# Fourteen weight means in other stages, and two attention-value groups ahead of two weight splits

## What was changed

The tensors, the tiles and their count stay the same. The value stage takes 2 means in each of its first 28 steps, where it took 2 and 3 in turn. One mean follows every fourth step of the Q/K stage, and one each the attention-value groups 14 to 19. The groups 12 and 13 go ahead of the splits of the tiles 48 and 49 on ACT and DVE; group 13 also issues a load of vscr.

```diff
@@ ring order @@
             ring_order.append(("M", nm))
             nm += 1
-    VB_MEANS = [(2, 3)[b % 2] if b < 28 else 1 for b in range(32)]
+        if s % 4 == 3:
+            ring_order.append(("M", nm))
+            nm += 1
+    VB_MEANS = [2 if b < 28 else 1 for b in range(32)]
...
     ring_order += [("W", 48), ("W", 49)]
+    for j in range(6):
+        ring_order.append(("M", nm))
+        nm += 1
     WO_MEANS = [(1 if u < 10 else 2) for u in range(32)]
@@ ACT, Q/K stage @@
                 mean(m)
                 m += 1
+            if s % 4 == 3:
+                mean(m)
+                m += 1
             if s >= 1:
@@ ACT, behind the value stage @@
         v_evict(31)
         v_spill(31)
+        av_slot(12)
         w_hi(48)
         for d in range(3):
             s_.wait_ge(vs_done[d], 16 * (11 if d < 2 else 10))
         vg_load(8)
+        av_slot(13)
         w_hi(49)
...
-        for j in range(NAVIN, AVX):
+        for j in range(NAVIN + 2, AVX):
             av_slot(j)
+            if j < 20:
+                mean(m)
+                m += 1
```

## What the kernel has to compute

```python
mod = (_silu(c) @ wmod).reshape(1, 6, 1, -1)          # sa, ca, ga, sb, cb, gb
h = _layernorm(x) * (1 + ca) + sa
q, k, v = h @ Wq.T, h @ Wk.T, h @ Wv.T                # 8192 x 2048 each, f32
att = softmax(einsum('bnqd,bnkd->bnqk', q * SCALE, k))    # per token, 32 x 32 heads
diff = att[:, :, :16, :16] - lam * att[:, :, 16:, 16:]
out = einsum('bnah,bhnd->bnad', diff, v)              # attention-value groups
out = out * rsqrt(mean(out * out) + EPS) * (1 - LAM_INIT)
x = x + ga * (out @ Wo.T + bo)

def weight_quant(w):
    scale = 1.0 / jnp.clip(jnp.mean(jnp.abs(w)), EPS)
    return jnp.clip(jnp.round(w * scale), -1.0, 1.0) / scale

h = _layernorm(x) * (1 + cb) + sb
inter = silu(bitlinear(h, w_gate)) * bitlinear(h, w_up)   # w_gate, w_up: 8192 x 2048
x = x + gb * h_bitlinear(inter, w_down)               # w_down: 2048 x 8192
```

## The kernel as it stood

| | |
|---|---|
| median of 3 runs | 3287.8 us (3286.93 to 3421.05) |
| profiled execution, its own time | 3300.79 us |
| its span, slowest core (core 0) | 3299.2 us; the cores 3262.6 to 3299.2 us |
| PE busy | 3071.5 us, 93% |
| DVE busy | 1805.1 us, 55% |
| ACT busy | 1322.9 us, 40% |
| DMA | 850.70 MB, mean 258 GB/s |
| means (line 790, ACT) | 192, 1979 ns each |
| Q/K stage, 179 to 857 us | PE busy 673.9 us of 678, DMA share 0.86 to 0.89 |
| value stage, 857 to 1250 us | PE busy 356.1 us of 393, DMA share 0.93 to 1.01 |
| attention-value groups, 1320 to 1373 us | PE busy 20.8 us of 53, DMA share 0.64 |

### Profiler output for the unedited kernel

One profiled execution on the slowest core, in us unless ns is written; L12 is line 12 of the kernel. 1 busy time (PEld: TensorE's weight loads), 2 busy tenths in 40 slices (PEclk: granted clock), 3 DMA queues, 4 the chain that ended last, 5 costly groups with the idle time before them and its releaser, 6 DMA issues.

```text
span 3299.2 us, 48253 instructions; the slowest of 8 cores (3262.6 to 3299.2 us)
## 1 busy us (share of the span) xinstructions
PE 3071.5 (93%) x18884; PEld 1778.7 (54%) x19068; DVE 1805.1 (55%) x1812; ACT 1322.9 (40%) x1238; POOL 152.9 (5%) x224
## 2 busy tenths in 40 slices
PE   6899999999899898699998899999999998989999
PEld 3234444444688777454443444444444443878888
DVE  4753232323132225654666876576666687988851
ACT  2343232323356553356776555554554502011100
POOL 0000000000000000000001110001001010000000
PEclk9889999999999899899999999999999999999999
DMA  9879597979999995658998888779979873775854
GB/s 315 264 250 304 184 309 230 305 235 304 266 279 307 290 285 177 194 204 291 312 317 279 302 258 285 261 233 302 297 250 297 257 271 102 262 240 197 275 179 145
DMA packets 192576, 850.70 MB, mean 258 GB/s; under 512 B 16480, under 2 KB 73824, under 8 KB 110816
## 3 DMA queue, kind: packets, MB, share of 16 engines
q1 hardware_dynamic: 97552, 680.06, 65.0%
q10 hardware_dynamic: 70800, 83.63, 9.0%
q0 software_dynamic: 24000, 83.90, 6.7%
HBM read 746.87 MB, written 100.66 MB: 257 GB/s over the span
## 4 chain that ended last, share of the span: by engine, by line
PE 64%; DMA 17%; DVE 7%; DVEq 4%; ACT 4%; issue 3%; ACTq 1%; SPq 0%; POOL 0%; POOLq 0%
PE PS L1158 20%; PE PS L1355 20%; PE PS L1417 7%; PE PS L1315 5%; PE PS L1198 4%; DMA AR<-wuP 4%; DMA AR<-wP 3%; PE PS L1365 3%; DMA AR<-kscr 2%; DMA AR<-wgP 2%; DMA AR<-wmP 2%; PE PS L1124 2%; DMA AR<-wdP 1%; DVEq L2016 1%; ACT AR L992 1%
## 5 line engine op out<-in xcount | busy, mean ns | idle before, releaser
L1355 PE MATMUL PS<-AR 128*128 128x512 bf16 x4010 | 903.2, 382 | 10.9 <-ACT AR L959 4.6
L1355 PEld LDWEIGHTS PS<-AR 128*128 128x128 bf16 (+1 forms) x4096 | 403.0, 98 | 539.0 <-issue 91.4
L1158 PE MATMUL PS<-AR 128*128 128x512 bf16 x3008 | 672.1, 383 | 16.1 <-ACT AR L864 9.1
L790 ACT ACTIVATE AR<-AR 128x2048 f32<-128x2048 f32 x192 | 379.4, 1979 | 388.2 <-DMA AR<-wgP 236.3
L1158 PEld LDWEIGHTS PS<-AR 128*128 128x128 bf16 x3072 | 302.5, 99 | 384.3 <-issue 28.7
L1417 PE MATMUL PS<-AR 128*128 128x256 bf16 x4096 | 462.9, 277 | 29.0 <-DVE AR L1942 16.9
L1516 DVE TENSOR_TENSOR AR<-AR 128x2048 bf16<-128x2048 f32 x80 | 184.9, 2313 | 535.1 <-ACT AR L785 534.9
L1417 PEld LDWEIGHTS PS<-AR 128*128 128x128 fp8e4 x4096 | 405.8, 99 | 85.5 <-issue 33.5
L992 ACT ACTIVATE AR<-AR,ppt 128x2048 int16<-128x2048 f32 x192 | 377.5, 1991 | 86.8 <-DMA AR<-wgP 39.9
L1198 PE MATMUL PS<-AR 128*128 128x256 bf16 x3072 | 353.8, 278 | 1.6 <-DVE AR L1516 1.6
L1315 PE MATMUL PS<-AR 128*128 128x512 bf16 x1502 | 336.6, 382 | 7.4 <-ACT AR L959 5.6
(11 more groups left out here) (170 smaller groups left out, 2207.5 us busy)
## 6 DMA issues: line engine op xcount, KB each, us to landing
AR<-wgP SPq DMA_DIRECT2D x128, 1024.0 KB, 10.1
AR<-wuP SPq DMA_DIRECT2D x128, 1024.0 KB, 11.3
AR<-wdP SPq DMA_DIRECT2D x128, 1024.0 KB, 10.2
AR<-wmP SPq DMA_DIRECT2D x96, 1024.0 KB, 11.5
AR<-wP SPq DMA_DIRECT2D x80, 1024.0 KB, 10.7
AR<-tD SPq DMA_DIRECT2D x64, 1024.0 KB, 6.1
AR<-uscr ACTq DMA_DIRECT2D x12, 2048.0 KB, 23.2
tD<-AR POOLq DMA_DIRECT2D x64, 256.0 KB, 9.5
```

Source lines behind the costliest of these rows:

```text
L790: s_.activation(sl, sl, AF.Abs, accum_out=redp[:, m:m + 1]).then_inc(mean_done, 1)
L1158: mm = t.matmul(bank, wt[:, ci * 128:(ci + 1) * 128], HH[:, half, q, ci, :], start=(k == 0), stop=(k == 47))
L1355: mm = t.matmul(bank[:, :], w[:, ci * 128:(ci + 1) * 128], H2Q[h][:, ci * 512:(ci + 1) * 512], start=(ci == 0), stop=(ci == 15))
```

## A guess before measuring

The prediction took the value stage to be bound by its loads, DMA 0.93 to 1.01 busy up to 1250 us. Its terms, -28 - 4 + 0 + 6 - 6 = -32 us, took 3287.8 to 3256 us, 8 times in 10 between 3232 and 3288 us.

## Measured

Faster: a run takes 0.64% less time than it did.

| | before | after |
|---|---|---|
| median | 3361.3 us (10 runs, 3286.93 to 3585.5) | 3274.05 us (10 runs, 3263.98 to 3682.82) |
| ratio, 95% interval | | 0.9936 (0.9914 to 0.9959) |
| span of the slowest core, profiled run | 3299.2 us | 3277.0 us |

Some runs of either kernel, with a lower granted clock on one die or both, are left out of the ratio; they are what lifts the median of before from 3287.8 us in its first three runs to 3361.3 us in ten. The ratio of 0.9936 is 21 us of 3287.8 us (13 to 28 us by the interval): the kernel is faster, clearly beyond its uncertainty and by less than 2%.

A forecast was written before the change was run, and what follows sets the result against it.

The forecast's parts named there:

- The value stage: Value stage, 857 to 1319 us: fourteen loads fewer save 28 us of TensorE read-back waits and about 4 us of clock dips.
- The first read-back wait: Start of the value stage: the first kscr wait mostly stays, as its read-back is issued there while the ring still loads.
- One part of the mechanism: Value stage: ACT, taking loads and means in fixed order, issues the Q/K read-back late behind late loads; no separate size.
- The Q/K stage: Projections of Q and K: eight more loads, 29 us of DMA, fit into roughly 85 us left over; cost 0.
- The attention-value groups: Stretch 1320 to 1373 us, DMA 0.64 busy: six added means cost +6 us, two groups brought ahead give -6 us.
- +6 us for six means: Attention-value groups: one mean of two hides in a 2.96 us gap; three of 2 us stay exposed on ACT.
- -6 us for two groups moved: Ahead of the splits: two groups fill the 6.4 us in which ACT waited for the vscr store.
- The rival named in the forecast: Attention-value groups turn DMA-bound: six means each wait 6 us, costing 36 us; about 3291 us, no gain; no own chance given.

## Afterwards

### Why the prediction was right in its direction and off in size

**The main cause.** The kernel is 21 us faster (ratio 0.9936, 0.9914 to 0.9959) because fourteen 1 MB loads fewer stand in the DMA-bound value stage, so that the read-back of the scratch tensors (kscr and vscr hold K and V of the projections until the attention needs them) lands sooner and TensorE waits less for it: by the mean of the cores 33.5 us of waiting for kscr became 13.6 us, 8.5 us for vscr became 0, and the stage fell from 456.3 to 422.7 us. With fourteen loads that nothing reads put back into the stage, and no work of ACT with them, it took 445.4 us, the waits were back at 26.4 and 4.3 us, and the kernel took as long as before (1.0004, 0.9977 to 1.003).

**The value stage, forecast -32 us (28 of waits, 4 of clock): right in the main, its size not settled better than 25 to 34 us.** It gave 33.6 us between the two profiles, but the profiled execution of before is a long one. Against the kernel that moved the two groups alone, which runs the same program up to the end of this stage (448.1 us), the stage gave 25.4 us with the whole change (422.7 us) and 27.9 us with the means moved alone (420.2 us). The waits for kscr and vscr fell by 28.4 us between the two profiles, but by 17.2 us from the kernel with the groups moved (30.8 us) to the whole change, so how the gain divides into waits and clock stays open. The first read-back wait was expected to stay, and did: on core 0 its load landed after 29.2 us before and 30.6 us after. The clock came back with the waits, from 0.91 to 0.98 granted in 1060 to 1150 us on core 0.

One part of the mechanism was off. The forecast had ACT issuing the read-back late behind late loads, and the change letting it issue sooner. The larger part is that the read-back itself lands sooner with less traffic beside it. Counted from the begin of the stage, by the mean of the cores, the read-back for the third of the four blocks of scores was issued 6.9 us sooner with the change and landed in 31.2 instead of 41.1 us; that for the second was issued no sooner (104.9 us, before 104.6 us) and landed in 26.9 instead of 31.1 us. With the fourteen loads put back and no work of ACT with them, the third was issued as with the change (190.9 and 190.4 us) but landed in 35.9 instead of 31.2 us, the fourth in 37.1 instead of 29.8 us, and the stage lost 22.7 us.

**The Q/K stage (projections of Q and K), forecast 0 for eight more loads: right.** The value stage began at 860.2 us with the means moved alone and at 860.1 us with the groups moved alone, which has none of the eight; the matmuls of this stage have no gap for loads to widen.

**The attention-value groups, forecast +6 us for six means and -6 us for two groups moved, together 0: this step failed.** The stretch from the end of the value stage to the first matmul of the output projection grew from 48.6 to 52.8 us. Each term alone came out near its size: with all fourteen means moved and the groups left where they were the stretch was 54.0 us, 5.4 us more than before, and with the groups moved alone 43.1 us, 5.5 us less. What failed is their sum, and the reason given for the first:

- The two terms were added as if independent. With the groups moved the six means cost 9.3 us (43.5 us with the six left out, 52.8 us with them), and with the means in place the groups gave 1.2 us (54.0 to 52.8 us).
- The six means were priced by ACT's time, three exposed passes of 2 us. With the groups moved they cost hardly by ACT's time: six passes of ACT without loads cost 1.6 us, six 1 MB loads without passes 13.1 us.

The forecast counted the free share of the DMA engines in this stretch and put the loads themselves at nothing. How they cost time is seen at ACT, which in the change waits for no weight tile in this stretch: it waits at its own issue instructions, 15.4 us by the mean of the cores against 9.3 us without the six means. Here is ACT's timeline on core 0 of the kernel after (start, us, instruction, idle before it and its cause); line 847 issues a 512 KB load of vscr, line 898 is the next root that a group needs:

```profile
1307.82 8.90 ACTq L847 DMA_DIRECT2D AR<-vscr  x1
...
1316.83 0.21 ACT L898 ACTIVATE rmst<-rmst 128x4 f32<-128x4 f32 x1 [7.44 <-issue]
...
1322.74 7.18 ACTq L847 DMA_DIRECT2D AR<-vscr  x1
...
1330.02 0.21 ACT L898 ACTIVATE rmst<-rmst 128x4 f32<-128x4 f32 x1 [6.08 <-issue]
```

Before there was one such hold, on this core and on each of the others (4.3 to 8.3 us):

```profile
1336.83 7.87 ACTq L841 DMA_DIRECT2D AR<-vscr  x1
...
1344.81 0.21 ACT L889 ACTIVATE rmst<-rmst 128x4 f32<-128x4 f32 x1 [7.39 <-issue]
```

With six more weight loads under way the two xT loads of 2 MB that ACT issued ahead of it take longer, and on all eight cores the issue of a second vscr load is held as well. Landing times in this stretch on core 0 (KB each, median us), with the six loads left out:

```profile
AR<-xT ACTq DMA_DIRECT2D x2, 2048.0 KB, 17.6
AR<-vscr ACTq DMA_DIRECT2D x6, 512.0 KB, 5.8
```

and after:

```profile
AR<-xT ACTq DMA_DIRECT2D x2, 2048.0 KB, 25.8
AR<-vscr ACTq DMA_DIRECT2D x6, 512.0 KB, 11.7
```

With the means moved and the groups left where they were, the same six loads cost time in another place: ACT idled 9.1 us at its issues, no more than before (9.8 us), but the vscr loads landed late (the median of six loads was 12.5 to 20.3 us from core to core, before 5.1 to 5.9 us), and TensorE waited 4.9 us for them by the mean of the cores. How much of the 5.4 us there is the loads' and how much the passes' was not tried.

The Trainium skill's page "DMA: Bandwidth & Descriptors", section "Issuing engines are not separate DMA queues", says that loads from different engines run on the same 16 DMA engines and interleave. The trace agrees: SP's loads slow ACT's from 17.6 to 25.8 us. The same section calls the time to initiate a DMA usually small beside the DMA itself. The trace of core 0 agrees for four of the six vscr loads of this stretch, whose issue took 0.37 to 0.46 us, and not for the two held ones: their issue took 8.90 of the 28.2 us and 7.18 of the 17.2 us from its start to the landing.

**The rival named in the forecast**, that this stretch turns DMA-bound with each of the six means waiting 6 us for its tile, 36 us in all, had the right resource and the wrong wait: DMA is 0.90 busy there, but ACT waits for no tile, and the six cost 9.3 us, a quarter of that. (With 36 us in place of the 6 us of the forecast's sum that rival gives 3286 us; its 3291 us counts both.)

**The sum.** The measured terms are -25 to -34 us and +4 us, so 21 to 29 us less; the ratio says 21 us, 13 to 28. The forecast of 32 us lies outside that interval. Of the 11 us between it and the measured 21, the groups' stretch takes 4.2; the others are not assigned, and the lower end of the value stage's gain, 25.4 us against 32, would account for them. Between the two profiles the mean span of the cores falls by 26.9 us (3285.8 to 3258.9), but over 27 executions of the kernel before and 8 of the kernel after it falls by 16.5 us (3271.9 to 3255.4): terms taken between these two profiles alone come out too large by some 10 us in all.

### What to carry to other kernels

A load that nobody waits for was not free in a stage whose DMA was 0.93 to 1.01 busy: with fourteen more of them, as in the kernel before, a read-back that TensorE waited for landed in 41.1 instead of 31.2 us. So look at the landing time of the load at the end of the critical wait, and move background loads to a stage where the compute engine has no gaps. Before putting them into a stretch with a free DMA share, ask which other loads run there and which engine issues them: here its instructions were held at the issue, which no wait for a tile shows. Two terms that act on the same chain are not to be added: +5.4 and -5.5 us made +4.2 us here. Price the second with the first in place. And before the stages of two profiles are compared, see whether either profiled execution is a long one of its kernel.

### What was not expected of the hardware

An engine that issues DMAs was held at the issue. With two 2 MB loads of xT from ACT under way (landing in 25.8 us), the issue of a 512 KB load took 8.90 and 7.18 us where others took 0.37 to 0.46 us, and ACT's next computation stood behind it. In the kernels with the two groups moved, ACT idled 9.3 us at issues in this stretch without the six SP loads, 15.4 us with them and their passes, and 20.0 us with them and no passes (means of the cores). With the groups left where they were the six loads did not add to it (9.1 us, before 9.8 us). That the queue ahead of the held load is what holds it was not tried by itself.
